# Look-up layer from rounded parts in three passes, and scores of the first unit ahead of the last projections

### Which function is being tuned?

```python
def _ghost_linear(x, idx, lut):
    w = lut[idx]
    return jnp.einsum('bsh,oh->bso', x, w)
gate = _ghost_linear(x, gate_idx, lut)      # INTER = 688, HIDDEN = 256
up = _ghost_linear(x, up_idx, lut)
h = jax.nn.silu(gate) * up
return _ghost_linear(h, down_idx, lut)
...
x = x + _L1_attn_ref(_layernorm(x), ...)    # the delta rule
x = x + _L1_ffn_ref(_layernorm(x), ...)     # the look-up layer
```

### What does the change do?

Every product of the look-up layer is made as rounded x rounded + rest x rounded + rounded x rest, with operands of type fp32r. ScalarE makes the rounded parts (a copy that rounds), GpSimd the rests of the weights and VectorE the rests of the activations (a subtraction). The weights are split in units 9 to 15 of the loop, one part a unit, at the end of ScalarE's and GpSimd's work of that unit. Two `up` tiles, not one, are issued ahead of `down(n)`. Ahead of the loop, `project_pair(7)` moves behind `scores(0)` and `transpose_queries(0)`.

```diff
@@ -62,6 +62,10 @@
 DELTA_WORK = 35520
 
 LATE_STEP = 8
+
+FFN_GATES = 9
+
+ROUNDED_AT, ROUNDED_SIZE = 8192, 15104
 
 LOWER_QUARTERS = (0, 2, 1)
 PAIRS32 = [(slice(SUB * q, SUB * (q + 1)), slice(SUB * (q + 1), SUB * (q + 2))) for q in range(0, QB, 2)]
@@ -1221,6 +1225,7 @@
     take = mem.take
     bn6, mean_var = take(TOKEN_TILES, 6), take(TOKEN_TILES, 2)
     var_eps, rstd = take(TOKEN_TILES), take(TOKEN_TILES)
+    xnT_at = mem.at
     xnT = take(KD, TOKENS)
     kT, kn0 = take(2, DKV, SEQ), take(2, DKV, P)
     v_tok, kk = take(2, NT, DKV, P), take(2, NT, DKV, P)
@@ -1238,6 +1243,7 @@
     state = [take(DREP, P) for _ in range(2)]
     u_at = mem.at
     u_blocks = [take(DREP, P) for _ in range(U_BUFFERS)]
+    gates_at = mem.at
     gates = take(n_units, DREP * P)
     gamma, bT, wt = take(DREP, P), take(DREP, P), take(DREP, P)
     shared_at = mem.at
@@ -1324,10 +1330,18 @@
     qs_ready, o_ready, sum_o_ready, rms_step, rms_ready = sem("qs_ready"), sem("o_ready"), sem("sum_o_ready"), sem("rms_step"), sem("rms_ready")
     gated_ready, gatedT_mm, gatedT_ready, y_mm, x_added = sem("gated_ready"), sem("gatedT_mm"), sem("gatedT_ready"), sem("y_mm"), sem("x_added")
     state_mm, state_ready, last_squares = sem("state_mm"), sem("state_ready"), sem("last_squares")
-    after = Arena(mem.tensor, mem.size)
+    after = Arena(mem.tensor, conv_at + 3 * TOKENS)
     after.at = conv_at
-    final = FinalNorm(mem, after, sem, x_tile)
-    lut = LutLayer(after, sem, final, C, banks, x_tile, x_outs)
+    rows_after = Arena(mem.tensor, xnT_at + TOKEN_TILES * D)
+    rows_after.at = xnT_at
+    rounded_after = Arena(C["delta_rounded"], u_at - ROUNDED_AT)
+    rounded_after.at = after.size - ROUNDED_AT
+    last_after = Arena(C["delta_rounded"], u_at + TOKENS - ROUNDED_AT)
+    last_after.at = u_at - ROUNDED_AT
+    weights_after = Arena(C["delta_rounded"], min(gates_at + FFN_GATES * DREP * P - ROUNDED_AT, ROUNDED_SIZE))
+    weights_after.at = gates_at - ROUNDED_AT
+    final = FinalNorm(mem, rows_after, rounded_after, sem, x_tile)
+    lut = LutLayer(weights_after, after, rounded_after, last_after, sem, final, C, banks, x_tile, x_outs)
 
     @block.sync
     def _(sp):
@@ -1420,6 +1434,8 @@
             pool.tensor_tensor(rms, rms_b, C["neg_half"][:, 0:DREP], ALU.pow).then_inc(rms_ready, 1)
             if n + 2 < n_units:
                 decayed_kk(n + 2)
+            if n >= FFN_GATES:
+                lut.weight_rests(pool, n - FFN_GATES)
         for t in range(TOKEN_TILES):
             final.rstd_by(pool, C, t)
 
@@ -1598,10 +1614,10 @@
         project_pair(6)
         for n in range(n_units):
             open_gate(n)
-        project_pair(7)
         pe.wait_ge(silu_g_ready, n_units)
         scores(0)
         transpose_queries(0)
+        project_pair(7)
         keep_busy(pe, C, banks[7], 8)
         pe.wait_ge(u_stored, 16)
         keep_busy(pe, C, banks[7], 4)
@@ -1892,6 +1908,9 @@
                 conv_tanh(j)
             if LATE_TILE + n < len(TILES):
                 conv_start(LATE_TILE + n)
+            if n >= FFN_GATES:
+                act.wait_ge(gated_ready, DREP * FFN_GATES)
+                lut.round_weights(act, n - FFN_GATES)
         final.copy_by(act, banks[0], 0)
         for half in range(2):
             heads = slice(half * DREP // 2, (half + 1) * DREP // 2)
@@ -2198,24 +2217,28 @@
             if t > 1:
                 final.rows_by(dve, t - 1)
         final.rows_by(dve, TOKEN_TILES - 2)
+        final.rest_by(dve, banks[0], 0)
         add_output(n_units - 1)
         dve.wait_ge(x_added, n_units)
         final.stats_by(dve, TOKEN_TILES - 1)
         final.rows_by(dve, TOKEN_TILES - 1)
+        for t in range(1, TOKEN_TILES):
+            final.rest_by(dve, banks[t], t)
         lut.sums(dve)
 
 
 class FinalNorm:
 
 
-    def __init__(self, mem, after, sem, x_tile):
+    def __init__(self, mem, rows_after, after, sem, x_tile):
         self.x_of = lambda t: x_tile(*divmod(t, 2))
         self.bn6, self.mean_var = mem.take(TOKEN_TILES, 6), mem.take(TOKEN_TILES, 2)
         self.var_eps, self.rstd = mem.take(TOKEN_TILES), mem.take(TOKEN_TILES)
-        self.xn, self.xnT = after.take(TOKEN_TILES, D), after.take(KD, TOKENS)
+        self.xn = rows_after.take(TOKEN_TILES, D)
+        self.x_hi, self.x_lo = after.take(KD, TOKENS), after.take(KD, TOKENS)
         self.moments, self.var_ready = sem("final_moments"), sem("final_var_ready")
         self.rstd_ready, self.xn_ready = sem("final_rstd_ready"), sem("final_xn_ready")
-        self.xnT_psum, self.xnT_ready = sem("final_xnT_psum"), sem("final_xnT_ready")
+        self.xnT_psum, self.x_hi_ready, self.x_lo_ready = sem("final_xnT_psum"), sem("final_x_hi_ready"), sem("final_x_lo_ready")
 
     def stats_by(self, dve, t):
         dve.bn_stats(self.bn6[:, t, :], self.x_of(t)).then_inc(self.moments, 1)
@@ -2243,19 +2266,45 @@
 
     def copy_by(self, act, bank, t):
         act.wait_ge(self.xnT_psum, t + 1)
-        act.activation(self.xnT[:, :, t * P:(t + 1) * P], bank[:, 0:KD * P].rearrange("p (k n) -> p k n", k=KD),
-                       ACT.Copy).then_inc(self.xnT_ready, 1)
+        act.activation(self.x_hi[:, :, t * P:(t + 1) * P],
+                       bank[:, 0:KD * P].rearrange("p (k n) -> p k n", k=KD), ACT.Copy).then_inc(self.x_hi_ready, 1)
+
+    def rest_by(self, dve, bank, t):
+        part = slice(t * P, (t + 1) * P)
+        dve.wait_ge(self.x_hi_ready, t + 1)
+        dve.tensor_tensor(self.x_lo[:, :, part], bank[:, 0:KD * P].rearrange("p (k n) -> p k n", k=KD),
+                          self.x_hi[:, :, part].bitcast(F32), ALU.subtract).then_inc(self.x_lo_ready, 1)
 
 
 class LutLayer:
 
 
-    def __init__(self, after, sem, final, C, banks, x_tile, x_outs):
+    def __init__(self, weights_after, after, rounded_after, last_after, sem, final, C, banks, x_tile, x_outs):
         self.final, self.C, self.banks, self.x_tile, self.x_outs = final, C, banks, x_tile, x_outs
-        self.gate, self.hT = [after.take(TOKENS) for _ in range(2)], [after.take(TOKENS) for _ in range(2)]
+        self.gu_hi, self.down_hi = weights_after.take(KD, 2, FI), weights_after.take(FTILES, D)
+        self.gate, self.hT = [after.take(TOKENS) for _ in range(2)], after.take(TOKENS)
+        self.h_hi = [rounded_after.take(TOKENS) for _ in range(3)]
+        self.h_lo = [rounded_after.take(TOKENS) for _ in range(2)] + [last_after.take(TOKENS)]
         self.up_mm, self.gate_ready, self.hT_ready = sem("lut_up_mm"), sem("lut_gate_ready"), sem("lut_hT_ready")
+        self.h_hi_ready, self.h_lo_ready = sem("lut_h_hi_ready"), sem("lut_h_lo_ready")
+        self.w_hi_ready, self.w_lo_ready = sem("lut_w_hi_ready"), sem("lut_w_lo_ready")
         self.down_mm, self.x_done = sem("lut_down_mm"), sem("lut_x_done")
         self.rows = lambda n: min(P, FI - n * P)
+        whole, last = slice(0, P), slice(0, self.rows(FTILES - 1))
+        up_parts = [[(C["ffn_gu"][:, k, half, :], self.gu_hi[:, k, half, :], C["ffn_gu_lo"][:, k, half, :])] for half in range(2) for k in range(KD)]
+        down_part = lambda rows, tiles: (C["ffn_down"][rows, tiles, :], self.down_hi[rows, tiles, :], C["ffn_down_lo"][rows, tiles, :])
+        self.weight_parts = up_parts + [[down_part(whole, slice(0, 2))], [down_part(whole, slice(2, 4))],
+                                        [down_part(whole, slice(4, 5)), down_part(last, slice(5, 6))]]
+        self.n_parts = sum(len(parts) for parts in self.weight_parts)
+
+    def round_weights(self, act, i):
+        for weights, rounded, _ in self.weight_parts[i]:
+            act.activation(rounded, weights, ACT.Copy).then_inc(self.w_hi_ready, 1)
+
+    def weight_rests(self, pool, i):
+        for m, (weights, rounded, rest) in enumerate(self.weight_parts[i]):
+            pool.wait_ge(self.w_hi_ready, i + m + 1)
+            pool.tensor_tensor(rest, weights, rounded.bitcast(F32), ALU.subtract).then_inc(self.w_lo_ready, 1)
 
     def stores(self, sp):
         for t in range(TOKEN_TILES):
@@ -2265,32 +2314,48 @@
         sp.wait_ge(self.C["stored"], 16 * TOKEN_TILES)
 
     def products(self, pe):
-        banks, C = self.banks, self.C
-        pe.wait_ge(self.final.xnT_ready, TOKEN_TILES)
+        banks, C, final = self.banks, self.C, self.final
+        pe.wait_ge(final.x_hi_ready, TOKEN_TILES)
+        pe.wait_ge(final.x_lo_ready, TOKEN_TILES - 1)
+        pe.wait_ge(self.w_lo_ready, self.n_parts)
 
         def up(n):
             rows = self.rows(n)
+            if n == 1:
+
+                pe.wait_ge(final.x_lo_ready, TOKEN_TILES)
             if n >= 2:
                 pe.wait_ge(self.hT_ready, n - 1)
+            tile = slice(n * P, n * P + rows)
             for half in range(2):
-                for k in range(KD):
-                    mm = pe.matmul(banks[2 * half + n % 2][0:rows, :], C["ffn_gu"][:, k, half, n * P:n * P + rows],
-                                   self.final.xnT[:, k, :], start=(k == 0), stop=(k == KD - 1))
```

(45 more changed lines are left out.)

### What does the profiler show before the change?

How to read it: one execution, slowest core, us unless ns; L and a number is a source line. 1 busy time by engine, 2 the same in 40 slices (tenths; PEclk the granted TensorE clock), 3 DMA queues, 4 the chain that set the end, 5 groups by cost and what they waited for, 6 DMA issues and landing times.

```text
span 522.8 us, 10301 instructions; the slowest of 8 cores (510.8 to 522.8 us)
## 1 busy us (share of the span) xinstructions
PE 468.5 (90%) x3630; PEld 322.0 (62%) x3630; DVE 384.3 (74%) x898; ACT 298.1 (57%) x859; POOL 93.9 (18%) x107
## 2 busy tenths in 40 slices
PE   3687799799899969879999999999998888997997
PEld 1355577567599945445444557766676576675554
DVE  3599699798566675789998688888988666675212
ACT  0256597697175405868523576787768567654200
POOL 4100000001354020300000222233224223222000
PEclk9879999999988868887888889999999889999999
DMA  6884397600000000013002000000000000000001
GB/s 166 236 187 96 97 310 238 214 1 1 1 2 2 0 3 1 10 21 81 0 1 91 15 7 8 6 7 7 5 7 9 7 7 4 0 2 2 0 0 41
DMA packets 30514, 24.72 MB, mean 47 GB/s; under 512 B 18560, under 2 KB 28928, under 8 KB 29440
## 3 DMA queue, kind: packets, MB, share of 16 engines
q1 hardware_dynamic: 27568, 21.72, 15.9%
q10 hardware_dynamic: 2896, 2.34, 1.6%
HBM read 20.53 MB, written 2.82 MB: 45 GB/s over the span
## 4 chain that ended last, share of the span: by engine, by line
PE 46%; issue 8%; DVE 4%; ACT 3%; POOL 2%; ACTq 0%; DVEq 0%; POOLq 0%
PE bank L1522 6%; PE bank L1430 5%; PE bank L1634 4%; PE psum_scores L2277 3%; PE bank L397 3%; PE bank L1673 3%; PE psum_scores L1459 2%; PE bank L2285 2%; PE bank L1652 2%; PE psum_scores L1430 2%; PE bank L1513 1%; PE psum_scores L1499 1%; DVE delta_work L1909 1%; PE psum_scores L1469 1%; PE bank L1623 1%
## 5 line engine op out<-in xcount | busy, mean ns | idle before, releaser
L2001 DVE SCALAR_TENSOR_TENSOR delta_work<-delta_work 128x128 f32<-128x128 f32 x64 | 35.7, 616 | 5.9 <-POOL delta_work L1420 5.7
L1762 ACT ACTIVATE g_incl<-incl,g_parts 128x128 fp32r<-128x128 f32 x128 | 39.0, 395 | 0.0
L1420 POOL TENSOR_TENSOR delta_work<-delta_work,neg_half 128x4 f32<-128x4 f32 x16 | 16.1, 1007 | 114.8 <-DVE delta_work L2182 114.8
L1430 PE MATMUL bank<-delta_work,qkv_w 128*128 128x512 f32 x64 | 34.3, 675 | 2.4 <-DVE delta_work L1909 2.4
L1909 DVE SCALAR_TENSOR_TENSOR delta_work<-bank,conv_w,delta_work 128x506 f32<-128x506 f32 (+2 forms) x48 | 34.4, 740 | 2.0 <-ACT delta_work L1730 1.2
L612 POOL TENSOR_TENSOR rounded_work<-gate_up,rounded_work 128x512 fp32r<-128x512 f32 x9 | 11.5, 1285 | 126.6 <-ACT rounded_work L597 126.6
L1522 PE MATMUL bank<-g_w,delta_work 128*128 128x512 f32 x64 | 33.8, 699 | 0.0
L1634 PE MATMUL bank<-o_w,delta_work 128*128 128x256 f32 x128 | 30.5, 381 | 1.1 <-ACT delta_work L1856 0.8
L2097 DVE TENSOR_TENSOR delta_work<-delta_work 128x220 f32<-128x220 f32 (+20 forms) x118 | 30.4, 358 | 0.1
L1634 PEld LDWEIGHTS bank<-o_w,delta_work 128*128 128x128 f32 x128 | 24.1, 190 | 10.3 <-issue 6.8
L300 PE MATMUL bank<-lut_one_hot,lut_diag 128*32 128x344 bf16 (+1 forms) x648 | 25.4, 314 | 3.5 <-DVE lut_one_hot L333 3.4
(11 more groups left out here) (322 smaller groups left out, 1162.8 us busy)
## 6 DMA issues: line engine op xcount, KB each, us to landing
qkv_w<-in_qkv_wT SPq DMA_DIRECT2D x1, 3072.0 KB, 23.5
gate_up<-in_gate_up SPq DMA_DIRECT2D x1, 2304.0 KB, 11.7
lut_index_bf<-scratch_index SPq DMA_DIRECT2D x12, 172.0 KB, 4.9
g_w<-in_g_wT SPq DMA_DIRECT2D x1, 2048.0 KB, 26.2
o_w<-in_o_wT SPq DMA_DIRECT2D x1, 2048.0 KB, 15.4
lut_index_bf<-scratch_index SPq DMA_DIRECT2D x12, 128.0 KB, 3.1
down<-in_down SPq DMA_DIRECT2D x1, 1152.0 KB, 17.3
delta_work<-scratch_kk SPq DMA_DIRECT2D x4, 256.0 KB, 4.8
```

The costliest lines, as they stand in the source:

```text
L1430: mm = pe.matmul(tile_bank(j), C["qkv_w"][:, k, TILES[j] * P:(TILES[j] + 1) * P], xnT[:, k, :], start=(k == 0), stop=(k == KD - 1))
L1762: last = act.activation(g_incl[:, part, r, :], C["incl"], ACT.Copy, scale=g_parts[:, part, b, c, h:h + 1].bitcast(F32))
L2001: dve.scalar_tensor_tensor(o, o, rms[:, r:r + 1], gate(n)[:, r * P:(r + 1) * P], ALU.mult, ALU.mult).then_inc(gated_ready, 1)
```

### How fast was the old version?

| | before |
|---|---|
| median of 2 runs | 530.35 us (528.87 to 531.83) |
| profiled execution | 524.62 us; span of the slowest core 522.8 us |
| spans of the eight cores | 510.8 to 522.8 us |
| mean granted TensorE clock | 0.912 and 0.915 on cores 0 and 1, 0.959 to 0.973 on the others |
| busy share on the slowest core | TensorE 90%, VectorE 74%, ScalarE 57%, GpSimd 18% |
| experts, rounding copy 128x512 (L597, ScalarE) | 622 ns |
| experts, rest 128x512 and 128x256 (L612, L620, GpSimd) | 1285 ns and 837 ns |
| look-up layer, silu (L2302) and product (L2310) | 0.60 us and 0.69 us a tile |

### What did the forecast say?

TensorE alone was taken to set the pace in the look-up layer, the last 35 us. Terms -7.6 + 0.5 + 1.5 + 2 + 0.5 + 1 gave -2.1 us, shaded to -3: 527.4 us, range 521.5 to 533 us.

### Faster or slower?

Run time went up by 3.1%.

| | before | changed |
|---|---|---|
| median | 530.35 us (10 runs) | 541.78 us (11 runs) |
| ratio to before | | 1.031 (95% interval 1.025 to 1.038): slower |
| profiled execution, its slowest core | 524.6 us, 522.8 us | 544.8 us, 543.1 us |
| spans of the eight cores | 510.8 to 522.8 us | 526.8 to 543.1 us |

The ratio is not the quotient of the two medians: it leaves out slow executions, in which the cores of one die (0 to 3 or 4 to 7) were over 1% longer at a lower granted clock or the time was over 1.5% above the kernel's best, while the medians are those of all.

What follows compares the result with a forecast made beforehand.

Steps and rivals of the forecast that it cites:

- 2 us for the splitting in the loop: Loop's late units: added GpSimd weight rests and seven ScalarE copies were allowed 2 us over seven units.
- The strongest opposite way: Look-up layer at clock 0.81 gains only 2.1 us, loop loses 1 us in each of seven units: near 538 us.
- the clock only for the look-up layer: Look-up layer: denser products may lower TensorE's clock from 1.00; 28.8 us at 0.81 throughout, 1 us allowed.
- 1.5 us ahead of the final root: After the loop: two last GpSimd weight rests of 0.84 us delay the first final reciprocal root by about 1.5 us.
- 7.6 us less: Look-up layer: 72 rounded products of each kind take 23.3 us instead of 30.9 us, saving 7.6 us.
- half a microsecond back: Look-up layer: copies and rests of h hide under TensorE except after the last tile, costing perhaps 0.5 us.
- The moved projection: Ahead of the loop: early scores save nothing, and waiting for the last gate adds about 0.5 us.

### Why was the prediction wrong?

The prediction was 527.4 us, within 2%, from 521.5 to 533.0; measured were 541.8 us, and a ratio of 1.031 (1.025 to 1.038) of the kernel before.

**The main cause.** At the end of each of the seven last units GpSimd now subtracts rounded weights from weights, and it does so beside VectorE's four gating operations. Around the start of unit 12 on core 4, with both running, the four took 4.70 us instead of 2.14 us, TensorE waited 3.38 us instead of 0.83 us for the addition behind them, and then ran at half pace (2.08 us for a group that takes 1.16 us). Units 9 to 14 went from 65.9 to 83.2 us there. With the subtractions left out and as many products made from the rounded weights alone, the kernel took 523.0 us against 531.2 of the kernel before, and those units 66 to 68 us; with seven such subtractions added to the old kernel and nothing else changed, it took 535.8 us against 520.7, and those units 78 to 79 us.

**The step that failed: 2 us for the splitting in the loop.** The prediction gave it 2 us over seven units. Measured are 17.3 us over the six from 9 to 14 on core 4, of which 15.5 vanish with the subtractions, and more in the seventh. It reckoned with GpSimd's own schedule: 1.64 us free, 1.7 us needed, a wait for the copy. That was the wrong account. (Its count was short as well: 2752 columns are the four parts of 688, and the two parts of 512 in units 13 and 14 were left out.) When GpSimd was held up 1.76 us at the same places by a power of eight columns, which moves hardly any data, those units took 65.2 us. What an added GpSimd instruction does to the VectorE instruction running beside it was not in the sum, although the trace of before shows it: on core 4 the gating took 2.14 us ahead of unit 12, beside GpSimd's product of 128x512, and 1.13 us in unit 15, where none runs. The Trainium skill, page "SBUF — State Buffer", section "Who interferes with whom", states that a VectorE instruction with two SBUF inputs contends with a GpSimd instruction that reads SBUF, since its second input comes through an interface that both share. The trace agrees: the stretched instruction reads two tensors from SBUF, and GpSimd instructions that read 128x512 or 128x688 stretch it while one that reads 128x8 does not, though it lasts as long. The subtractions write as much as they read, and no run here separates the two.

**The strongest opposite way had the place right and the size wrong.** It let the loop lose 1 us in each of seven units and ended near 538 us, above the prediction's own upper bound of 533. The loss was 1.2 to 5.4 us a unit on core 4, and it blamed the clock in the look-up layer, which stayed at 1.00 there.

**What doubled the loss: TensorE's clock in the loop.** The prediction considered the clock only for the look-up layer, with 1 us. There it stayed at 1.00; over units 9 to 14 its mean fell from 0.97 to 0.86. On core 4 it fell from 2.4 to 1.2 GHz six times instead of once, five of them during a wait of 1.5 to 3.4 us for the late addition or within 1.4 us of its end. With the waits filled by throwaway matmuls, the granted clock there was 1.00 and the units took 74.0 us instead of 83.2 us, with the gating as slow as in the changed kernel; 1.6 us of this difference lie ahead of the first filler, so the fillers gave back 7.6 us: about half of the loss is the clock. The Trainium skill, page "TensorE: Matmul & The Clock Gate", section "HAM oscillation — how this bites in real kernels", tells of short bursts of matmuls between waits that each start at the lower clock; on cores 2 to 5 of this trace the group behind the wait of 3.4 us does so and takes 2.08 us, on cores 0 and 1 it takes 1.23 and 1.16 us behind the same wait.

**1.5 us ahead of the final root, where the stage lost 5.2.** From the start of unit 15 (a unit is counted from ScalarE's copy of the delta) to the first product of the look-up layer core 4 took 20.1 us instead of 14.9. About half of this is the loop's loss once more: TensorE waited 2.01 us instead of 0.99 for the addition, and the two groups of eight behind it took 1.98 and 1.91 us instead of 1.16 and 1.06. The other half stands at the final root. The two last subtractions took 1.40 us and moved it as forecast, but the clock fell behind the wait: the eight matmuls of the last output projection took 2.96 us instead of 1.97, the four fillers 1.16 instead of 1.03. With powers that only hold GpSimd in the subtractions' place this half stayed (17.7 us), and without either the way was 14.9 us again.

**The products: 7.6 us less, half a microsecond back; measured 6.0 less.** The mechanism was right, the term a little too large. Taken from the expert layer and scaled by its clock, a product of 512 columns was put at 0.216 us and one of 256 at 0.108; measured were 0.233 and 0.119 us, which makes 72 x 0.352 = 25.3 us instead of 23.3 (the old layer took 31.7 us, not 30.9). The scaling by the clock was the error: a product of 256 columns took 0.133 us in the expert layer at 0.81 and 0.119 us here at 1.00, a quotient of 0.89 and not 0.81. That the rounding copies and subtractions of the activations hide under TensorE was right: it is busy for all of the 25.7 us, and behind the last product the kernel took 0.25 us longer, not 0.5.

**The moved projection: 0.5 us; measured about 2.** It has no part in the loop's loss: with the pair in its old place the late units took 79 to 84 us. But ahead of the loop, from the first product of the gates to unit 0's copy of the delta, all eight cores of the changed kernel took 52.5 to 53.7 us, and seven of eight took 50.4 to 50.7 us before (one 52.2). With the pair back in its old place six of eight took 50.4 to 50.7 us again. TensorE waited 7.82 us instead of 6.49 us on core 4, and the scores behind the wait took 2.04 us instead of 1.02, at a granted clock of 0.50.

### What carries over to other kernels?

Price an instruction added to an idle GpSimd by what VectorE runs at that moment and by what stands behind that on the path, not by GpSimd's own free time: here 1.7 us of free work cost up to 5.4 us a unit. In a loop where TensorE already has little slack, every microsecond of new waiting may be paid twice, so count the matmuls behind the wait at half pace as well. A control that holds the engine for as long with no data tells traffic from lateness in one run.

### What did the hardware show beyond that?

The same subtraction costs nothing a few microseconds later: moved clear of the gating, where it took 1.64 us, it left the loop's units 12 and 13 on core 4 at 11.2 and 10.5 us, beside 11.1 and 10.5 us in the kernel before.

Units 0 to 8, which no part of the change but the moved projection precedes, took 104.2 us on most cores but 117 to 119 us on cores 0, 1, 6 and 7 of the changed kernel's profile, at a granted clock of 0.81 and 0.85 instead of 0.98 to 1.00. Profiles of the kernels with the subtractions moved in GpSimd's order and with the projection pair in its old place have it too, on two and four cores. It is not shown to belong to the subtractions: in executions without a trace, pairs of cores of the kernel before and of the one without subtractions were as much longer at the same mean clock (531 us at 0.91 and 0.92 on cores 0 and 1 beside 511 to 523 us on the others, and 523 us beside 509 to 519 us). The comparison of cores 2 to 5, which do not show it, gives the measured ratio already: core 4 went from 513.4 to 528.5 us, 2.9%. What causes it stays open. With the subtractions moved, and with the pair in its old place, the look-up layer took 29.1 us instead of 25.7 on two cores each, at a granted clock of 0.81: that is the fall of the clock that the prediction feared there and put at 28.8 us, and it costs 3.3 us.
